# Selective scan: nine drives of a batch made on TensorE with diagonal matrices, row broadcasts sent by way of DRAM

## The edit

Nine pairs of a batch (PE_PAIRS) get their drive from TensorE: du is transposed into SBUF in blocks of 128 steps (dut_sb), ScalarE scales an identity by a column of transposed B to a diagonal matrix (diag_sb), and the product of the two is the drive, in PSUM. The decay of these pairs goes to SBUF, into the ring of drives. GpSimd keeps seven drives, VectorE 16. The rows of C, and those of B for GpSimd, are stored to DRAM from bcrest_sb once per chunk and loaded back by DMA, broadcast over the partitions; the spreads and ScalarE's copies of those rows are gone. Some PSUM banks move, and B's spread has one bank throughout.

```diff
-POOL_PAIRS = (4, 7, 14, 17, 19, 22, 24, 26, 28, 30)
+POOL_PAIRS = (4, 7, 16, 18, 22, 26, 30)
+PE_PAIRS = (11, 13, 15, 19, 21, 23, 25, 27, 29)
...
         def decay(i):
-            return bank(DECAY_BANK + i % 2)
+            k, h = i // 2, i % 2
+            if k in PE_PAIRS:
+                return drive_sb[:, (2 * ring_pairs(k) + h) % NDRV, :]
+            return bank(DECAY_BANK + h)
...
+                def load_c_row(k):
+                    c, n, slot = k // NSTATE, k % NSTATE, k % NCROW
+                    if n == 0:
+                        sp.wait_ge(S["rows_stored"], count("rows_stored", 16 * c + 16))
+                    if k >= NCROW:
+                        sp.wait_ge(S["hc_ready"], count("hc_ready", k - NCROW + 1))
+                    elif b > 0:
+                        sp.wait_ge(S["gelu_ready"], MM * NC * b)
+                    sp.dma_start(crow_sb[:, slot, :],
+                                 rows[NC * b + c, NSTATE + n:NSTATE + n + 1, :].to_broadcast([128, CT])
+                                 ).then_inc(S[CROW_LOADED[slot]], 16)
...
+                def store_rows(c):
+                    sp.wait_ge(S["bcrest_ready"], count("bcrest_ready", c + 1))
+                    sp.dma_start(rows[NC * b + c, :, :], bcrest_sb[0:32, :]).then_inc(S["rows_stored"], 16)
+
+                store_rows(0)
+                for k in range(NPAIR - 1):
+                    if k == 12:
+                        store_rows(1)
+                    load_c_row(k)
+                    if k + 4 in POOL_PAIRS:
+                        load_b_row(k + 4)
...
-                def store_c_row(k):
-                    act.wait_ge(S["row_ready"], count("row_ready", c_row(k) + 1))
-                    if k >= NCROW:
-                        act.wait_ge(S["hc_ready"], count("hc_ready", k - NCROW + 1))
-                    nc.scalar.activation(crow_sb[:, k % NCROW, :], bank(ROW_BANK_S),
-                                         ACT.Copy).then_inc(S["row_stored"], 1)
...
+                def diagonal(k):
+                    m, c, n = pe_pairs(k), k // NSTATE, k % NSTATE
+                    act.wait_ge(S["bt_stored"], count("bt_stored", c + 1))
+                    if m >= 2:
+                        act.wait_ge(S["pedrive_ready"], count("pedrive_ready", 2 * m - 2))
+                    for t in range(CT // 128):
+                        last = nc.scalar.activation(diag_sb[:, m % 2, t, :], C("ident"), ACT.Copy,
+                                                    scale=bt_sb[:, c, t, n:n + 1])
+                    last.then_inc(S["diag_ready"], 1)
...
                     for h in range(NH):
-                        if k >= 1:
-                            act.wait_ge(S["state_ready"], count("state_ready", 2 * k + h - 1))
+                        if k in PE_PAIRS:
+                            act.wait_ge(S["state_ready"], count("state_ready", 2 * k - 2))
+                        elif k >= 1:
+                            act.wait_ge(S["state_ready"], count("state_ready", 2 * decay_before(k) + h + 1))
...
-                    if k < NPAIR - 1:
-                        store_c_row(k)
-                    if k + 4 in POOL_PAIRS:
-                        store_b_row(k + 4)
...
+                    if k + 2 in PE_PAIRS:
+                        diagonal(k + 2)
+                    if k == 2:
+                        store_bt(0)
+                    if k == 9:
+                        store_dut(0)
...
+                        elif k in PE_PAIRS:
+                            dve.wait_ge(S["pedrive_ready"], count("pedrive_ready", 2 * pe_pairs(k) + h + 1))
+                            d = bank(PE_DRIVE_BANK + h)
...
+                def transpose_du(c):
+                    pe.wait_ge(S["du0_ready"], count("du0_ready", 1))
+                    pe.wait_ge(S["bt_stored"], count("bt_stored", 1))
+                    pe.wait_ge(S["relu1_ready"], count("relu1_ready", 1))
+                    if c == 1:
+                        pe.wait_ge(S["du1_ready"], count("du1_ready", 1))
+                        pe.wait_ge(S["state_ready"], count("state_ready", 2 * PE_PAIRS[pe_pairs(NSTATE) - 1] + 2))
+                    for t in range(CT // 128):
+                        for h in range(NH):
+                            at = t % 2 * DI + h * 128
+                            last = mm(bank(PE_DRIVE_BANK + t // 2, at, at + 128),
+                                      du_sb[:, c, h, t * 128:(t + 1) * 128], C("ident"), start=True, stop=True)
+                    last.then_inc(S["dut_ready"], 1)
+
+                def pe_drive(k):
+                    m, c = pe_pairs(k), k // NSTATE
+                    pe.wait_ge(S["dut_stored"], count("dut_stored", c + 1))
+                    pe.wait_ge(S["diag_ready"], count("diag_ready", m + 1))
+                    for h in range(NH):
+                        if m >= 1:
+                            pe.wait_ge(S["state_ready"], count("state_ready", 2 * PE_PAIRS[m - 1] + h + 1))
+                        for t in range(CT // 128):
+                            last = mm(bank(PE_DRIVE_BANK + h, t * 128, (t + 1) * 128),
+                                      dut_sb[:, t, h * 128:(h + 1) * 128], diag_sb[:, m % 2, t, :], start=True,
+                                      stop=True)
+                        last.then_inc(S["pedrive_ready"], 1)
...
                 for k in range(NPAIR):
-                    if k + 2 < NPAIR and k + 2 not in POOL_PAIRS:
+                    if k + 2 < NPAIR and k + 2 not in POOL_PAIRS and k + 2 not in PE_PAIRS:
                         spread_b(k + 2)
-                    if k + 4 in POOL_PAIRS:
-                        row(b_row(k + 4), (k + 4) % NSTATE, (k + 4) // NSTATE)
-                    if k + 1 < NPAIR:
-                        row(c_row(k + 1), NSTATE + (k + 1) % NSTATE, (k + 1) // NSTATE)
+                    if k == NPAIR - 1:
+                        last_row()
+                    if k + 1 in PE_PAIRS:
+                        pe_drive(k + 1)
                     if k >= 3:
                         sums(k - 3)
```

More of the change, by code:

```diff
@@ L55 @@
     "delta0_ready": 1, "delta1_ready": 1, "du0_ready": 1, "du1_ready": 1,
-    "brep_ready": NPAIR - len(POOL_PAIRS), "row_ready": NPAIR + len(POOL_PAIRS), "row_stored": NPAIR + len(POOL_PAIRS) - 1,
-    "drive_ready": NPAIR - len(POOL_PAIRS), "pooldrive_ready": len(POOL_PAIRS),
+    "brep_ready": NPAIR - len(POOL_PAIRS) - len(PE_PAIRS),
+    "bt_ready": NC, "bt_stored": NC, "dut_ready": NC, "dut_stored": NC,
+    "diag_ready": len(PE_PAIRS), "pedrive_ready": 2 * len(PE_PAIRS), "row_ready": 1, "rows_stored": 16 * NC,
+    "crow0_loaded": 128, "crow1_loaded": 128, "crow2_loaded": 128, "crow3_loaded": 112,
+    "brow0_loaded": 16 * ((len(POOL_PAIRS) + 1) // 2), "brow1_loaded": 16 * (len(POOL_PAIRS) // 2),
+    "drive_ready": NPAIR - len(POOL_PAIRS) - len(PE_PAIRS), "pooldrive_ready": len(POOL_PAIRS),
     "decay_ready": 64, "state_ready": 64, "carry_ready": NSTATE,
@@ L142, in build @@
         brow_sb = sb("brow_sb", [128, NBROW, CT])
+        dut_sb = sb("dut_sb", [128, CT // 128, DI])
+        diag_sb = sb("diag_sb", [128, 2, CT // 128, 128])
+        bt_sb = sb("bt_sb", [128, NC, CT // 128, NSTATE])
         out_sb = sb("out_sb", [128, QT, D])
@@ L181, in bank @@
             return ps[rows, k * CT + a:k * CT + b]
[L183 to L188, removed]
+        B_BANK, SIDE_BANK, PE_DRIVE_BANK, Y_BANK, DECAY_BANK = 0, 1, 2, 4, 6
+        XBC_BANK, XDT_BANK = [4, SIDE_BANK], [5, 3]
+        IN_BANK = [0, 1, 3, 1] + [SIDE_BANK] * 4
+        MAMBA_BANK = [SIDE_BANK, 7]
+        Q_BANK, K_BANK = [SIDE_BANK, 5], [SIDE_BANK, 6]
         def banks(k, n, rows=slice(0, 128)):
@@ L193, in decay, with pe_pairs, ring_pairs, decay_before @@
         def decay(i):
-            return bank(DECAY_BANK + i % 2)
+            k, h = i // 2, i % 2
+            if k in PE_PAIRS:
+                return drive_sb[:, (2 * ring_pairs(k) + h) % NDRV, :]
+            return bank(DECAY_BANK + h)
         def vector_pairs(k):
-            return sum(p not in POOL_PAIRS for p in range(k))
+            return sum(p not in POOL_PAIRS and p not in PE_PAIRS for p in range(k))
         def pool_pairs(k):
             return sum(p in POOL_PAIRS for p in range(k))
[L203 to L212, removed]
+        def pe_pairs(k):
+            return sum(p in PE_PAIRS for p in range(k))
+        def ring_pairs(k):
+            return sum(p not in POOL_PAIRS for p in range(k))
+        def decay_before(k):
+            return max(p for p in range(k) if p not in PE_PAIRS)
         OPROJ_BANK = [7, 6]
@@ L223, in build @@
         V_BANK = 4
-        MEANSQ = [4, 5, 3, 4, 7, 7, 6, 7, 1, 0]
+        MEANSQ = [4, 5, SIDE_BANK, 4, 7, 7, 6, 7, 1, 0]
         loaded = sem("loaded")
@@ L238, in twice @@
             return tile.rearrange("p (w t) -> p w t", w=1).to_broadcast([128, 2, CT])
+        CROW_LOADED = ["crow0_loaded", "crow1_loaded", "crow2_loaded", "crow3_loaded"]
```

(103 more changed lines are left out.)

32 lines of the change are left out of this document (14 added, 18 removed).

## What the kernel has to compute

```python
def step(h, inp):
    x_t, d_t, B_t, C_t = inp
    dA = jnp.exp(d_t[:, :, None] * A)
    h = dA * h + d_t[:, :, None] * B_t[:, None, :] * x_t[:, :, None]
    y_t = jnp.sum(h * C_t[:, None, :], axis=-1)
    return (h, y_t)
```

## Where the time went without the edit

| | |
|---|---|
| profiled execution | 514.6 us, span 512.8 us |
| PE (TensorE matmul) | 410.7 us busy, 80% |
| DVE (VectorE) | 373.5 us busy, 73% |
| ACT (ScalarE) | 295.1 us busy, 58% |
| POOL (GpSimd) | 226.0 us busy, 44% |
| granted TensorE clock, mean | 0.943 of full speed |
| DMA | 5.02 MB in the span, mean 10 GB/s |

### One profiled run, no edit

How to read it: one execution, slowest core, us unless ns; L and a number is a source line. 1 busy time by engine, 2 the same in 40 slices (tenths; PEclk the granted TensorE clock), 3 DMA queues, 4 the chain that set the end, 5 groups by cost and what they waited for, 6 DMA issues and landing times. The chain is left out here.

```text
span 512.8 us, 5215 instructions
## 1 busy us (share of the span) xinstructions
PE 410.7 (80%) x1772; PEld 173.6 (34%) x1772; DVE 373.5 (73%) x404; ACT 295.1 (58%) x518; POOL 226.0 (44%) x118
## 2 busy tenths in 40 slices
PE   3854977878998779889978298787889786997985
PEld 1311332323343333333643033232334343332345
DVE  3689799999975565664267979999999457485614
ACT  5547785766721318665845769667675123486470
POOL 3518799999960000000000678999999000000010
PEclk9985998999998999999999579988999989999998
DMA  6000000000000000001010000000000000000001
GB/s 243 0 0 0 1 1 1 0 0 1 1 0 1 0 1 1 1 0 42 1 42 0 0 1 0 0 1 1 1 1 0 1 0 1 2 1 1 0 1 41
DMA packets 1610, 5.02 MB, mean 10 GB/s; under 512 B 304, under 2 KB 304, under 8 KB 1456
## 3 DMA queue, kind: packets, MB, share of 16 engines
q1 hardware_dynamic: 1584, 4.69, 2.6%
HBM read 3.64 MB, written 1.05 MB: 9 GB/s over the span
## 5 line engine op out<-in xcount | busy, mean ns | idle before, releaser
L360 POOL TENSOR_TENSOR hc_sb<-state_sb,crow_sb 128x1024 f32<-128x1024 f32 x62 | 145.7, 2363 | 71.6 <-DVE state_sb L812 71.5
L1064 PE MATMUL ps<-hc_sb,c_sb 128*128 128x512 f32 x256 | 128.5, 627 | 2.8 <-DVE dt_sb L771 2.3
L498 ACT ACTIVATE ps<-delta_sb,nega_sb 128x512 f32<-128x512 f32 x128 | 86.1, 689 | 46.8 <-DVE state_sb L812 39.4
L1026 PE MATMUL ps<-bc_sb,selbc_sb 96*128 96x512 bf16 x128 | 49.2, 413 | 52.3 <-ACT crow_sb L458 25.7
L365 POOL TENSOR_TENSOR delta_sb<-delta_sb,b_sb 128x512 f32<-128x512 f32 x4 | 4.2, 1039 | 188.2 <-DVE delta_sb L945 188.2
L1064 PEld LDWEIGHTS ps<-hc_sb,c_sb 128*128 128x128 f32 x256 | 50.9, 200 | 46.6 <-issue 36.0
L812 DVE TENSOR_TENSOR_SCAN state_sb<-ps,drive_sb 128x512 f32<-128x512 f32 x52 | 60.3, 1204 | 2.2 <-ACT ps L498 2.0
L765 DVE TENSOR_TENSOR drive_sb<-du_sb,ps 128x1024 f32<-128x1024 f32 x44 | 53.6, 1218 | 8.9 <-PE ps L1026 5.8
L1026 PEld LDWEIGHTS ps<-bc_sb,selbc_sb 96*128 96x128 bf16 x128 | 12.5, 99 | 107.2 <-ACT crow_sb L458 52.1
L346 POOL TENSOR_TENSOR pooldrive_sb<-du_sb,brow_sb 128x1024 f32<-128x1024 f32 x20 | 46.9, 2347 | 0.0
L570 ACT ACTIVATE state_sb<-ps 128x512 f32<-128x512 f32 (+3 forms) x80 | 35.3, 530 | 19.8 <-PE ps L1215 16.0
(11 more groups left out here) (174 smaller groups left out, 606.8 us busy)
## 6 DMA issues: line engine op xcount, KB each, us to landing
w_sb<-wts SPq DMA_DIRECT2D x1, 1365.0 KB, 8.6
x_sb<-x SPq DMA_DIRECT2D x2, 512.0 KB, 4.0
out<-out_sb SPq DMA_DIRECT2D x4, 256.0 KB, 2.1
state_sb<-convw SPq DMA_DIRECT2D x1, 512.0 KB, 6.2
c_sb<-cst SPq DMA_DIRECT2D x1, 337.0 KB, 4.9
w_sb<-wts SPq DMA_DIRECT2D x1, 314.5 KB, 5.2
b_sb<-b SPq DMA_DIRECT2D x1, 0.5 KB, 5.9
```

Of the source, the lines that this page charges most:

```text
L360: nc.gpsimd.tensor_tensor(hc_sb[:, slot:slot + 2, :], state_sb[:, st:st + 2, :], twice(crow_sb[:, k % NCROW, :]), ALU.mult).then_inc(S["hc ...
L498: nc.scalar.activation(decay(2 * k + h), delta_sb[:, c, h, :], ACT.Exp, scale=nega_sb[:, NSTATE * h + n:NSTATE * h + n + 1]).then_inc(S["d ...
L1026: return mm(to, selbc_sb[0:96, n, :], bc_sb[0:96, c, :], start=True, stop=True)
L1064: mm(bank(Y_BANK + h), C("ident"), hc_sb[:, (2 * k + h) % NHC, :], start=(k % NSTATE == 0), stop=(k % NSTATE == NSTATE - 1)).then_inc(S["h ...
```

## Expected

It took VectorE and GpSimd to bind the scan stage together: 7 us per batch, 14 for two, plus perhaps 1 per batch won early, less 1.5 per batch in waits, leaves 13 us; 505 us forecast, range 496 to 515.

## On the chip

The kernel now needs 2.9% less time.

| | before | after |
|---|---|---|
| median of four runs | 518.92 us (513.17 to 523.82) | 502.08 us (500.48 to 502.43) |
| ratio to before | | 0.9705, 95% interval 0.9621 to 0.979 |
| profiled execution | 514.6 us, span 512.8 us | 500.48 us, span 498.7 us |

A forecast was written before the change was run, and what follows sets the result against it.

The forecast's parts named there:

- VectorE and GpSimd bind the scan stage: Scan stage of each batch: both are bound together, GpSimd busy throughout, VectorE 23.9 and 24.6 of 25 us; both need relief.
- ScalarE's part: Per batch ScalarE loses 41 row copies, 24 us, and gets 36 small diagonals and a few copies, at most 24 us.
- perhaps 1 us per batch won early: Early in the scan stage, where ScalarE delays scans: perhaps 1 us gained per batch.
- GpSimd's 7.0 us per batch: Scan stage: GpSimd loses three of its ten drives per batch, at 2.35 us each, 7.0 us.
- VectorE's 7.3 us per batch: Scan stage: VectorE makes 16 drives instead of 22 per batch, at 1.22 us each, 7.3 us; its 64 scans stay.
- a few copies: ScalarE's new copies, which with 36 small diagonals would cost at most 24 us per batch and should be less.
- TensorE's load: Scan stage: eight 128x128 matmuls per new pair, about 2 us, 18 us per batch, near what TensorE's idle time can carry.
- about 5.5 us, just under 5.9: Two late pairs: TensorE's one drive and four sums take about 5.5 us, GpSimd's two products and half a drive 5.9.
- the 1.5 us per batch of waits: Scan stage: 1.5 us per batch lost again where scans wait for TensorE's drives.
- The transfers hide: Row loads are issued three products ahead, about 7 us, so their DMA transfers should hide.

The follow-up runs named there:

- GpSimd's ten drives: The changed kernel with GpSimd's drives back at ten a batch (pairs 20, 24, 28 added), VectorE making 13 and TensorE nine; 506.81 us.

## Looking back

### Why the prediction was right, and where its steps were wrong

The main cause of the measured gain is the new way of the rows of C and B, not the drives on TensorE. With the rows moved and no drive moved the kernel took 507.4 us where the one before took 518.0, a ratio of 0.9795, while the whole change has 0.9705: about 70% of the gain by the medians. The drives gave 5.4 us more by the medians. Of the 6.0 us between the two traced spans only 2.4 lie in the scan stages and in the stretch behind VectorE's last product; 3.4 lie in attention and MLP parts, which the drives don't touch. As they are built the drives take so much of TensorE that holding their operands in bf16, with all else the same, gave another 11.3 us: 490.8.

(A pair below is one of the 16 states in one half of a batch's steps; a batch has 32 pairs, 0 to 31.)

**VectorE and GpSimd bind the scan stage.** This was right for the kernel before: with the rows moved and no drive moved, GpSimd was busy 25.00 and VectorE 24.60 us of 25 late in the stage. That the stage shortens only if both are relieved was wrong: moving the rows relieved neither of any work and shortened it by 4.3 and 4.6 us in the two batches, because the early pairs were not bound by these two engines. From 31 to 55 us VectorE had waited 2.8 us for TensorE and 1.0 us for ScalarE; with the rows moved it waited 0.5 us and not at all.

**ScalarE's part, "perhaps 1 us per batch won early".** The size and the cause were wrong. The scan of pair 11 came 3.3 us sooner with the rows moved. ScalarE's time was not it: with 41 copies of 0.62 us put back in each batch, waiting for nobody, the kernel took 507.3 us. Nor was TensorE's: with as many spreads put back it took 505.8 us. That leaves the waits of the two on each other, which the kernel before shows (6.3 us of TensorE for ScalarE's copies of C, 3.8 of ScalarE for TensorE's rows of B, from 31 to 55 us) and the one with the rows moved doesn't. The one scan that waited for ScalarE, 1.0 us, waited behind a row copy that had itself waited 3.1 us for TensorE. This is reached by exclusion: no run put the waits back, and the shift of PSUM banks and of some of ScalarE's and TensorE's work by one pair, which came with the rows, was not tried alone. The row bank held one row, so TensorE walked no faster than ScalarE emptied it, came late to its first sums (48.1 against 41.2 us), ran at a granted clock of 0.50, which is 1.2 of 2.4 GHz, from 36 to 52 us, and once made VectorE wait 2.3 us for the spread of B behind other matmuls.

**GpSimd's 7.0 us per batch (three drives fewer).** In the right direction, with about half of the size. Three drives a batch taken from GpSimd and given to TensorE, with VectorE at 22, brought 7.7 us for two batches (507.4 to 499.7), 3.9 per batch; in the second batch 1.6 us of it lay ahead of VectorE's last product and 2.4 behind it, where the last sums wait for GpSimd's products. In the first batch only the part behind showed: the stage was 1.0 us longer, with TensorE's granted clock at 0.50 from 60 to 64 us.

**VectorE's 7.3 us per batch (six drives fewer).** As built this term brought nothing. With VectorE's 22 drives kept and only three pairs on TensorE the kernel took 499.7 us, no more than the 502.1 with VectorE at 16 and nine pairs on TensorE. The six drives moved the bound from VectorE to TensorE. VectorE's waits for TensorE and ScalarE in the scan stages show where the term went. For both batches they were 9.2 us before the change, 2.9 with three pairs a batch on TensorE and 17.2 with nine: 14.3 more, while six drives a batch are 14.6 us of VectorE's time. Of the 17.2, 6.5 us were waits for ScalarE's decays, and 5.7 of them stayed with the drives in bf16: in the changed kernel most come right behind ScalarE's copies of transposed du, which in turn wait for TensorE (a scan waited 1.14 us behind the first copy and 1.74 us behind the second). The prediction counted "a few copies" as ScalarE's time and not as a wait.

**TensorE's load.** That a drive pair costs about 2 us was right: 1.95 us in a row of the timeline, 1.78 from start to start. The failed step is "about 5.5 us, just under 5.9" for two late pairs, and the 1.5 us per batch of waits drawn from it. It counted a drive and four sums and left out what stands between them from pair 19 on: output projection, mean square, skip, Q and K, rows of 1.88, 1.02, 1.88, 1.02 and 1.02 us, 6.8 us in all. TensorE was then busy 25.00 us of 25 from 110 to 135 us, and VectorE waited for it: 3.1 us per batch before scans of these drives, twice the 1.5 forecast. The whole price was measured with the drives in bf16: a pair fell from 1.78 to 0.44 us, 12 us per batch less for TensorE by that step, and the kernel by 5.6 us per batch. By this measure, which counts more than the scans' waits, the loss was nearly four times the 1.5 us, and the stretch from pair 16 to pair 31 was even longer than before the change (51.0 against 49.7 us) in spite of fewer drives on VectorE and GpSimd.

The trace does not say "bound" by the busy share of matmuls alone. The Trainium skill, "Perfetto Trace Analysis", section "Identifying the Most-Contended Engine", warns that matmul busy time is a poor measure of how near TensorE is to its limit and names the achieved share of peak throughput and the share of weight loads instead. The trace agrees as to the direction, weight loads rose from 9.03 to 13.05 us of 25 between 120 and 145 us; but that is half of the time in a stretch where VectorE waited for TensorE, so what settled the question was the run with cheaper drives.

**The transfers hide.** Right: rows of C landed 3.3 us after their issue, and GpSimd had no wait for a row.

**The total.** 505 us was forecast and 502.1 measured, inside 496 to 515, but by errors that cancel: the early gain was three times as large as assumed, GpSimd's term was half as large, VectorE's was nothing, and TensorE's cost was two to four times as large. That the total came out within 3 us is luck. Besides, 3.3 of the 14.1 us between the two profiled executions lie in attention and MLP parts whose computation is the same. There the kernel before has a granted clock of 0.50 for some 3 us soon after each scan stage and the changed one has none; the kernels with the rows alone moved, with GpSimd's ten drives and with VectorE's 22 have it too, the one with bf16 drives not, and the two with ScalarE's or TensorE's time put back have it after the first stage alone. These parts took 235.7 to 237.3 us in the traces with two such dips, 235.0 and 236.1 with one, 233.4 and 233.9 with none. Why a kernel has them stays open: no run separates it. Drives on TensorE with the rows left in PSUM were not tried, since no PSUM bank is left for both.

### What to carry to other kernels

A row that one engine makes, a second empties and a third reads ties the walks of all three through its one buffer: here single waits of up to 3.1 us, between engines that were busy 7.4 and 12.4 of 16 us. Test such a chain apart from the busy time of its engines, by putting the work back without the waits, and look whether the change brings such a chain back elsewhere, as the copies of transposed du did. Before work is moved to an engine with room, list everything that its queue does in that stretch, not only the work that repeats with the loop. When two changes come together, run each alone: here the part that looked like plumbing made most of the gain.

### What the runs showed of the hardware

Making a 128x128 block product with new weights each time took 1.78 us for eight of them in fp32 and 0.44 us in bf16, a factor of four. The mean weight load of such a block in fp32 took 201 ns after the change and in bf16, in the kernel with bf16 drives, 98 ns. The Trainium skill, "TensorE: Matmul & The Clock Gate", section "LDWEIGHTS (loading the stationary operand)", gives the load as columns divided by 1.2 in ns, 107 ns for 128 columns; the bf16 loads are near that, the fp32 loads take nearly twice that, in each of the two records that an fp32 product has.

The granted clock can fall within a stretch in which TensorE is busy most of the time, 22.61 of 25 us from 95 to 120 us. In the changed kernel TensorE idled 1.80 us and 0.58 us before its sums of pair 16, waiting for VectorE's gating of the first half of the steps; it was busy 3.6 of the 6 us from 98 to 104 us, and the granted clock was 0.50, 1.2 of 2.4 GHz, from 104 to 106 us; the drive pair in it took 2.79 us instead of 1.95 and a scan waited 1.60 us for it. With GpSimd's ten drives, and in one batch of the kernel with VectorE's 22, it fell to 0.50 from 60 to 64 us, in code that was the same in runs that kept 1.00; each time pair 11 came some 2 us later, and with GpSimd's ten drives that is just what a scan waited longer for ScalarE, behind a copy of what TensorE delivered late (3.17 against 1.14 us).
